# Transposing the normed tiles on TensorE during the V projection, with the loads of x queued ahead of Wk

## What was changed

- V's normed tiles are no longer transposed by DMA. TensorE transposes each with eight 128 x 128 transposes against an identity matrix (a new input of 128 x 128 bf16) into half of `ps0`, and VectorE copies the 128 x 1024 result into `U0`.
- PSUM for V's tiles is now a ring of three (`ps3`, `ps1`, `ps2`) in place of four.
- For the first three tiles TensorE first makes the half that uses the first half of Wv, for all three, and then the other half. From the fourth tile on, the transposes of tile g + 1 stand before the matmuls of tile g.
- SyncE's queue holds the 16 loads of x in a row, each waiting only for its buffer. Wk, and the tables of cosines and sines behind it, are issued after the scale of tile 7, not of tile 3.
- VectorE does the statistics two tiles ahead of its copies. ScalarE runs one small Exp on a column at the start.

```diff
...
+    psh_of = lambda g: ps0[:, 512 * (g % 2):512 * (g % 2) + 512].bitcast(BF16)
+    psv_of = lambda g: (ps3, ps1, ps2)[g % 3]
...
-        def to_hT(g):
-            e.wait_ge(a_h, g + 1)
-            e.dma_start(out=U0[:].rearrange("p (c t) -> p c t", t=T)[:, :, 128 * g:128 * g + 128],
-                        in_=slot(hs, g, NB).rearrange("p (c j) -> p c j", j=128),
-                        transpose=True).then_inc(d_hT[g % NB], 16)
-            if g + NB < NT:
-                xload1(g + NB)
-
         def to_rT(r, U, g):
             e.wait_ge(v_rope, r + 1)
             e.dma_start(out=U[:].rearrange("p (c t) -> p c t", t=T)[:, :, 128 * g:128 * g + 128],
                         in_=slot(rop, r, NB).rearrange("p (c j) -> p c j", j=128),
                         transpose=True).then_inc(d_rT[r % NB], 16)
-        for g in range(NB):
+        for g in range(NT):
             xload1(g)
-        for g in range(NT):
-            to_hT(g)
+            if g == 0:
+                e.dma_start(out=idb[:], in_=id_h[:]).then_inc(d_id, 16)
...
         for g in range(NT):
             ln_scale(g)
             e.memset(Vp[:, g, :, 1, :], 1.0).then_inc(g_const, 1)
-            if g == 3:
+            if g == 7:
                 wload(W1[:], wk_h, d_wk)
                 e.dma_start(out=cosb[:], in_=cosT_h[:]).then_inc(d_tab, 16)
                 e.dma_start(out=sinb[:], in_=sinT_h[:]).then_inc(d_tab, 16)
...
-        for i in range(NB):
-            e.wait_ge(d_hT[i], 16 * (NT // NB))
+        e.wait_ge(t_tr, NT)
...
-        def proj(ps, g, W, landed=None):
-            for ng in range(2):
-                if landed is not None:
-                    e.wait_ge(landed[ng], 16)
-                for kc in range(NC):
-                    ins = e.matmul(ps[:, 512 * ng:512 * ng + 512],
-                                   U0[:, T * kc + 128 * g:T * kc + 128 * g + 128],
-                                   W[:, 1024 * kc + 512 * ng:1024 * kc + 512 * ng + 512],
-                                   start=(kc == 0), stop=(kc == NC - 1))
+        def proj_half(ps, g, W, ng):
+            for kc in range(NC):
+                ins = e.matmul(ps[:, 512 * ng:512 * ng + 512],
+                               U0[:, T * kc + 128 * g:T * kc + 128 * g + 128],
+                               W[:, 1024 * kc + 512 * ng:1024 * kc + 512 * ng + 512],
+                               start=(kc == 0), stop=(kc == NC - 1))
             return ins
-        for g in range(NT):
-            e.wait_ge(d_hT[g % NB], 16 * (g // NB + 1))
-            if g >= 4:
-                e.wait_ge(a_vev, g - 3)
+
+        def proj(ps, g, W):
+            proj_half(ps, g, W, 0)
+            return proj_half(ps, g, W, 1)
+
+        def to_hT(g):
+            e.wait_ge(a_h, g + 1)
             if g == 0:
-                proj(ps_of(g), g, W0, d_wv).then_inc(t_vp, 1)
-            else:
-                proj(ps_of(g), g, W0).then_inc(t_vp, 1)
+                e.wait_ge(d_id, 16)
+            if g >= 2:
+                e.wait_ge(v_hT, g - 1)
+            for c in range(NC):
+                ins = e.transpose(psh_of(g)[:, 128 * c:128 * c + 128],
+                                  slot(hs, g, NB)[:, 128 * c:128 * c + 128], idb[:])
+            ins.then_inc(t_tr, 1)
+
+        to_hT(0); to_hT(1)
+        for ng in range(2):
+            e.wait_ge(d_wv[ng], 16)
+            for g in range(3):
+                if ng == 0:
+                    e.wait_ge(v_hT, g + 1)
+                    if g < 2:
+                        to_hT(g + 2)
+                ins = proj_half(psv_of(g), g, W0, ng)
+                if ng == 1:
+                    ins.then_inc(t_vp, 1)
+        for g in range(3, NT):
+            if g + 1 < NT:
+                to_hT(g + 1)
+            e.wait_ge(v_hT, g + 1)
+            e.wait_ge(a_vev, g - 2)
+            proj(psv_of(g), g, W0).then_inc(t_vp, 1)
         e.wait_ge(d_wk, 16)
         for g in range(NT):
-            if g < 4:
+            if 1 <= g < 4:
                 e.wait_ge(a_vev, NT - 3 + g)
-            else:
+            elif g >= 4:
                 e.wait_ge(v_rope, g - 3)
             proj(ps_of(g), g, W1).then_inc(t_kp, 1)
...
+        def hT_out(g):
+            e.wait_ge(t_tr, g + 1)
+            e.tensor_copy(U0[:].rearrange("p (c t) -> p c t", t=T)[:, :, 128 * g:128 * g + 128],
+                          psh_of(g).rearrange("p (c t) -> p c t", t=128)).then_inc(v_hT, 1)
+        ln_hoist(0); ln_hoist(1)
         for g in range(NT):
-            ln_hoist(g)
+            hT_out(g)
+            if g + 2 < NT:
+                ln_hoist(g + 2)
...
         def h_apply(g):
             e.wait_ge(g_nmr, g + 1)
             if g >= NB:
-                e.wait_ge(d_hT[g % NB], 16 * (g // NB))
+                e.wait_ge(t_tr, g - NB + 1)
             e.activation(slot(hs, g, NB), slot(xs, g, NB), AF.Identity, bias=sl1(nmr, g),
                          scale=sl1(rstd, g)).then_inc(a_h, 1)
+
+        e.wait_ge(g_const, 1)
+        e.activation(ccol[:, 15:16], mhalf[:], AF.Exp)
         for g in range(3):
             h_apply(g)
         for g in range(NT):
             if g + 3 < NT:
                 h_apply(g + 3)
             e.wait_ge(t_vp, g + 1)
-            e.copy(Vp[:, g, :, 0:3:2, :], ps_of(g).rearrange("p (c w j) -> p c w j", w=2, j=64)).then_inc(a_vev, 1)
+            e.copy(Vp[:, g, :, 0:3:2, :], psv_of(g).rearrange("p (c w j) -> p c w j", w=2, j=64)).then_inc(a_vev, 1)
...
```

More of the change, by code:

```diff
@@ L40, in host_constants @@
     ones128 = np.ones((1, 128), dtype=bfd)
-    return ct, st, crow, cosTt, sinTt, ones128
+    ident = np.eye(128, dtype=bfd)
+    return ct, st, crow, ident, cosTt, sinTt, ones128
 def feature_order():
@@ L73, in build @@
     ct_h = H("ct", [128, 2052], BF16); st_h = H("st", [128, 2048], BF16); crow_h = H("crow", [1, 513], BF16)
+    id_h = H("ident", [128, 128], BF16)
     wm_h = [H("wrm", [128, 8192]), H("wim", [128, 8192])]
@@ L101, in build @@
     mhalf = sb("mhalf", [128, 1], F32)
+    idb = sb("idb", [128, 128])
     csum = sb("csum", [128, NSL], F32)
@@ L117, in build @@
     d_x = [S(f"d_x{i}") for i in range(NB)]
+    d_id = S("d_id")
     d_xr = [S("d_xr0"), S("d_xr1")]
     d_xl = [S("d_xl0"), S("d_xl1")]
-    d_hT = [S(f"d_hT{i}") for i in range(NB)]
     d_rT = [S(f"d_rT{i}") for i in range(NB)]
@@ L125, in build @@
     d_out = [S(f"d_out{i}") for i in range(NX)]
-    t_m, t_vp, t_kp, t_qp = S("t_m"), S("t_vp"), S("t_kp"), S("t_qp")
+    t_m, t_tr, t_vp, t_kp, t_qp = S("t_m"), S("t_tr"), S("t_vp"), S("t_kp"), S("t_qp")
     t_sc, t_pv, t_op, t_ff = S("t_sc"), S("t_pv"), S("t_op"), S("t_ff")
@@ L131, in build @@
     v_st, v_mv = S("v_st"), S("v_mv")
+    v_hT = S("v_hT")
     v_rs, v_rope = S("v_rs"), S("v_rope")
@@ L968, in make_inmaps @@
 def make_inmaps(ins):
-    ct, st, crow, cosTt, sinTt, ones128 = host_constants()
+    ct, st, crow, ident, cosTt, sinTt, ones128 = host_constants()
     f = perm_f_of_pos()
@@ L978, in make_inmaps @@
         wot=np.ascontiguousarray(ins["L0_attn_Wo"].T[:, phi]),
-        ct=ct, st=st, crow=crow, wrm=wrm, wim=wim, wrd=wrd, wid=wid, wro=wro, wio=wio,
+        ct=ct, st=st, crow=crow, ident=ident, wrm=wrm, wim=wim, wrd=wrd, wid=wid, wro=wro, wio=wio,
         biasrow=np.ascontiguousarray(ins["L0_ffn_bias"][phi].reshape(1, D)),
```

## The computation

```python
x = L0_attn_x                                   # (8, 2048, 1024) float32
# attention: 16 heads of 64, rotary embedding on q and k
x = x + _layernorm(_L0_attn_ref(_layernorm(x), Wq, Wk, Wv, Wo))
# FFT layer: real(ifft(fft(x) @ w)) + bias
x = x + _layernorm(_L0_ffn_ref(_layernorm(x), w_freq_real, w_freq_imag, bias))

def _L0_attn_ref(x, Wq, Wk, Wv, Wo):
    q = (x @ Wq.T).reshape(b, t, NH, DH)
    k = (x @ Wk.T).reshape(b, t, NH, DH)
    v = (x @ Wv.T).reshape(b, t, NH, DH)
    q = _apply_rope(q, cos, sin)
    k = _apply_rope(k, cos, sin)
    ...
    att = jax.nn.softmax(att * DH ** (-0.5), axis=-1)
    out = jnp.einsum('bhqk,bhkd->bhqd', att, v)
    out = out.transpose(0, 2, 1, 3).reshape(b, t, c)
    return out @ Wo.T
```

## The kernel as it stood

| | |
|---|---|
| time, median of 3 runs (lowest to highest) | 872.5 us (872.14 to 872.73) |
| profiled execution: its time; span of its slowest core | 873.29 us; 871.8 us |
| spans of the 8 cores | 864.7 to 871.8 us |
| TensorE matmul, busy | 798.7 us (92%) |
| ScalarE / VectorE / GpSimd, busy | 575.3 / 526.8 / 209.3 us |
| granted TensorE clock, share of full speed: 40 to 50 us; 50 to 60 us | 0.58; 1.00 |
| chain that ended last | TensorE 88%, DMA 6%, VectorE 3% |

### Profiler output for the unedited kernel

How to read it: one execution, slowest core, us unless ns; L and a number is a source line. 1 busy time by engine, 2 the same in 40 slices (tenths; PEclk the granted TensorE clock), 3 DMA queues, 4 the chain that set the end, 5 groups by cost and what they waited for, 6 DMA issues and landing times.

```text
span 871.8 us, 12288 instructions; the slowest of 8 cores (864.7 to 871.8 us)
## 1 busy us (share of the span) xinstructions
PE 798.7 (92%) x3538; PEld 337.1 (39%) x3609; DVE 526.8 (60%) x496; ACT 575.3 (66%) x593; POOL 209.3 (24%) x339
## 2 busy tenths in 40 slices
PE   0399999999499999999999999999999999999875
PEld 0144444443144344434444444444444444444331
DVE  2043379986695245555756575666765667566674
ACT  2045100004399789899988888989888898888412
POOL 4043100000000013520322333223322223221343
PEclk9789999999699999999999999999999999999988
DMA  9997494453550000070121011110111011111043
GB/s 179 188 236 176 63 179 79 80 80 69 191 194 1 1 1 1 5 142 1 41 56 37 26 37 46 40 38 25 37 37 49 25 38 37 40 46 36 25 107 111
DMA packets 81844, 60.99 MB, mean 70 GB/s; under 512 B 68979, under 2 KB 71156, under 8 KB 80756
## 3 DMA queue, kind: packets, MB, share of 16 engines
q1 hardware_dynamic: 76230, 51.43, 23.5%
q0 software_dynamic: 5552, 8.78, 6.7%
HBM read 43.82 MB, written 8.39 MB: 60 GB/s over the span
## 4 chain that ended last, share of the span: by engine, by line
PE 88%; DMA 6%; DVE 3%; issue 1%; ACT 1%; POOL 0%; SPq 0%; DVEq 0%; POOLq 0%; ACTq 0%
PE psA L593 26%; PE psB L612 25%; PE psB L549 9%; PE psA L549 9%; PE psB L665 5%; PE psB L637 5%; PE psB L458 4%; DMA U<-hr 4%; PE psA L665 1%; PE psB L669 1%; PE psA L637 1%; PE psB L460 1%; DMA x1g<-wim 1%; DMA xs<-x 1%; DVE rec L805 0%
## 5 line engine op out<-in xcount | busy, mean ns | idle before, releaser
L946 ACT ACTIVATE xs<-psA 128x1024 bf16<-128x1024 f32 x512 | 514.3, 1023 | 187.8 <-PE psA L593 172.8
L805 DVE RECIPROCAL rec<-psB 64x512 f32<-64x512 f32 x64 | 214.7, 3355 | 155.5 <-PE psB L612 154.6
L593 PE MATMUL psA<-hr,U 128*128 128x512 bf16 x1004 | 301.8, 381 | 3.4 <-issue 0.9
L612 PE MATMUL psB<-xs,U 128*128 128x512 bf16 x1003 | 301.8, 381 | 0.9
L612 PEld LDWEIGHTS psB<-xs,U 128*128 128x128 bf16 x1024 | 99.8, 98 | 122.5 <-issue 3.0
L593 PEld LDWEIGHTS psA<-hr,U 128*128 128x128 bf16 x1024 | 89.3, 97 | 139.6 <-issue 57.2
L549 PE MATMUL psA<-W,U 128*128 128x512 bf16 x377 | 90.2, 397 | 36.8 <-DMA U<-hr 36.4
L325 POOL TENSOR_SCALAR vv<-mv 128x1 f32<-128x1 f32 x64 | 16.7, 261 | 339.0 <-DVE mv L716 338.7
L348 POOL COPY hr<-U 64x512 bf16<-64x512 bf16 x64 | 39.6, 619 | 213.5 <-PE psA L593 134.5
L549 PE MATMUL psB<-W,U 128*128 128x512 bf16 x376 | 84.4, 379 | 0.4
L549 PEld LDWEIGHTS psA<-W,U 128*128 128x128 bf16 x384 | 38.7, 101 | 86.0 <-issue 44.1
(11 more groups left out here) (125 smaller groups left out, 512.4 us busy)
## 6 DMA issues: line engine op xcount, KB each, us to landing
xs<-x SPq DMA_DIRECT2D x32, 512.0 KB, 4.6
out<-x1g SPq DMA_DIRECT2D x15, 512.0 KB, 2.6
xs<-wrm SPq DMA_DIRECT2D x4, 1024.0 KB, 6.6
x1g<-wim SPq DMA_DIRECT2D x4, 1024.0 KB, 5.8
W<-wvt POOLq DMA_DIRECT2D x2, 1024.0 KB, 21.3
W<-wkpt POOLq DMA_DIRECT2D x1, 2048.0 KB, 25.3
W<-wqpt POOLq DMA_DIRECT2D x1, 2048.0 KB, 19.2
W<-wot POOLq DMA_DIRECT2D x1, 2048.0 KB, 15.8
```

The costliest lines, as they stand in the source:

```text
L593: ins = e.matmul(ps[:, 512 * k:512 * k + 512], U1[:, T * (h // 2) + 128 * kt:T * (h // 2) + 128 * kt + 128], qz[:, QG * (hc % NB):QG * (hc ...
L612: ins = e.matmul(pv, U2[:, o:o + 128], PT[:, 1024 * (i % NB) + 512 * k:1024 * (i % NB) + 512 * k + 512], start=(kt == 0), stop=(kt == NT - 1))
L805: e.reciprocal(rec[o:o + 64, :], pv[l:l + 64, :]).then_inc(v_rc, 1)
L946: e.activation(slot(PT, i, NB), pss_of(i), AF.Exp, scale=0.125).then_inc(a_exp, 1)
```

## Measured

Faster: a run takes 0.89% less time than it did.

The changed kernel takes 864.24 us (median of 4 runs, 862.99 to 864.97) against 872.32 us before: ratio 0.9911, 95% interval 0.9899 to 0.9922, so 8.1 us faster. In some executions the cores of one die show a lower granted clock and the kernel takes longer, up to 1001 us; every time and ratio here leaves those out. The profiled execution took 864.39 us; its slowest core spans 862.8 us, all cores 857.5 to 862.8 us.

The account below looks back on a forecast made before the run. The prediction took TensorE's waiting for data to bound the first 97.5 us, and TensorE itself K and Q. V ending near 88 us summed to about 9 us gained, 8 kept: 864.5 us, range 859 to 870.

Parts of the forecast that it names:

- The cause: V stage, first 97.5 us: TensorE idles 36.4 us for DMA transposes; replacing them ends V near 88 us instead of 97.5.
- The start by Wv: Kernel start: Wv's halves, issued at 1.6 and 2.8 us, land near 19 and 28 us and set TensorE's start.
- as even: Loads beside Wv: transposes off the DMA engines and later Wk balance x of tiles 4 to 7 now running there.
- The halves: First three tiles of V: first halves from 19 to 29 us, second halves take 5.2 us, to 34.5 us.
- The price of a transpose: Twelve later V tiles: a group of eight TensorE transposes costs 0.5 to 0.95 us, 6 to 11 us together.
- The slow matmuls: First halves of three V tiles: some 15 of 24 matmuls at 1.2 GHz, 0.40 us each, the rest 0.216 us.
- a sum of about 9 us: Whole kernel: V ends near 88 us instead of 97.5, K and Q only move forward; 8 us kept.

## Afterwards

### Why the prediction was right

The prediction was 864.5 us (859 to 870), faster; measured were 864.24 us against 872.32 us. The direction and the cause were right; that the number came out to 0.3 us is in part luck, since terms mis-sized in both directions cancelled.

**The cause: right, and shown.** The prediction said that the change cuts TensorE's waiting in the V stage, 36.4 us for normed tiles transposed by DMA. Before, the transpose of tile 1, the second tile, was in flight for 28.8 us, until 42.6 us, beside the loads of V's and K's weights, Wv and Wk. When in the kernel before only Wk was issued later (at 38.7 us), tile 1 came in time, but another transpose hung for 20.0 us beside Wk, and the kernel took 872.1 us, no faster. When Wk waited until all DMA transposes had landed, TensorE waited for no transpose after the first tile's, and V ended at 82.1 us, but TensorE then waited 10.5 us for Wk, and the kernel took 870.0 us. So in all three places tried, the load of Wk cost either held transposes or bare waiting as long as DMA did the transposes. With TensorE's transposes it costs neither: the changed kernel took 864.38 us with Wk issued after tile 3's scale and 864.24 us with Wk issued after tile 7's. This is the main cause of the measured 8.1 us: V ends at 86.6 us instead of 97.5 us, with 23.4 us in which TensorE can't work on V instead of 36.4 us. The prediction said no more than that the transposes "no longer share the DMA engines"; how they lost there came out of the runs. The smaller parts of the change (three PSUM buffers for V, earlier statistics, the early Exp) were not run by themselves; in the trace the chain to V's end goes from Wv's landing at 30.9 us through TensorE alone.

**The start by Wv: mis-sized.** Wv arrives in two halves. The prediction let them land near 19 and 28 us, as before, and took the loads of x for tiles 4 to 7 beside Wv "as even" with the transposes removed. They weren't: TensorE got the first half at 22.6 us, and the second landed at 30.9 us. With those loads of x held until Wv was there, it got the first at 19.0 us, the second had landed at 24.4 us, and the kernel took 861.6 us. So the early loads of x cost some 2 to 2.6 us of what the change could give.

**The halves: right, and larger than they look.** The prediction filled the wait for Wv's second half with the matmuls of three tiles that need only its first half. With whole tiles instead, 16 matmuls moved behind the landing, eight more ran slow after a wait of 3.7 us, and the kernel took 869.5 us. Of the 8.1 us, 5.3 us are lost without the halves, so TensorE's transposes by themselves give the smaller part. They go together: the halves need the columns of three tiles before 31 us, and in the kernel before the second tile's came at 42.6 us. Whether halves would also work with DMA transposes and Wk behind them was not run.

**The price of a transpose: mis-sized to the other side.** The prediction, from one-column matmuls, gave 0.5 to 0.95 us to a group of eight, 6 to 11 us for twelve. A group takes 0.45 us (56 ns per transpose), twelve take 5.4 us. That is just below the low end of the bound. The Trainium skill, in "TensorE: Matmul & The Clock Gate", Part 4: PE-mode transpose, gives about 390 ns for a 128 x 128 bf16 transpose in isolation and about 275 ns inside a kernel. The trace's record of one transpose is near that, 235 ns on the mean of 128, but back to back they cost TensorE 56 ns each, and the measurement decides.

**The slow matmuls: half of the forecast.** Some 15 matmuls at the clock's lower level, 0.40 us each, were forecast after the first wait; eight took 2.82 us, 0.35 us each, and the rest ran at 0.216 us. Together: the first half of Wv came 3.6 us later than forecast, the three first halves with their transposes took 7.7 us where 10 us were forecast, and TensorE waited 0.7 us for Wv's second half where no wait was forecast. So the second halves ended at 36.4 us instead of 34.5 us. The twelve groups of transposes then took 5.4 us, 3.1 us less than the middle of their forecast, and V ended at 86.6 us where 88 us was forecast. The prediction also kept 8 us of a sum of about 9 us without naming a loss; the loss behind V that the next paragraph tells of, which it did not foresee, filled that margin.

**What was given back: open.** The profiled executions' slowest cores gain 10.9 us at V's end (core 4 before, core 7 after), but 9.0 us in the span and 8.1 us in the median. Part is the choice of core: over all eight cores the first step of the rotary embedding of Q's last tile starts 9.65 us earlier on the mean (206.86 to 197.21 us), and the mean span falls by 8.25 us. TensorE's wait for the folded matrices of the FFT layer behind Q is 0.4 us longer on the mean (11.4 to 11.8 us). No run looked for the remaining 1 us.

### What to carry to other kernels

If an engine waits for DMA transposes while weights are loaded on another queue, moving the load may only move the stall, as it did here in both places tried. Eight 128 x 128 transposes on TensorE for 0.45 us and one 0.69 us copy by VectorE are the cheaper way where the waiting costs more than TensorE's time: here 6.6 us of transposes saved 13 us of waiting. When a big load opens the kernel, start with work that needs only its first part, and hold other loads that are not needed soon: here that was worth 5.3 us and some 2 to 2.6 us.

### What the runs showed of the hardware

- A DMA transpose of a 128 x 1024 bf16 tile, within SBUF, landed after 3.05 us with no load beside it, and after 13.1, 20.0 and 28.8 us beside weight loads cast from float32 on GpSimd's queue (Wv; Wk; both). The issuing queue was held up too: one issue took 15.3 us instead of 1.2 us. Loads of x on the same queue as the transposes did no such harm: with Wk behind the transposes, the 16 landed after a median of 4.6 us.
- The page counts 68,979 DMA packets under 512 B before and 52,227 after, 16,752 fewer, so the 16 transposes made about 1,050 small packets each. The Trainium skill, in "DMA: Bandwidth & Descriptors", Queues, rings and completion order, says that each DMA engine goes round between the queues that have work, one packet at a time. That fits a queue of many small packets losing to one of larger packets; no run here varied the packet size, so this explanation is argued, not shown.
- VectorE's copy of 128 x 1024 bf16 from PSUM to SBUF took 0.69 us; ScalarE's copy of as many float32 elements took 1.0 us.
